# Modulation of three token blocks by three passes of rounded and remaining parts

**Profiler page.** One profiled execution on the slowest core, in us unless ns is written; L12 is line 12 of the kernel. 1 busy time (PEld: TensorE's weight loads), 2 busy tenths in 40 slices (PEclk: granted clock), 3 DMA queues, 4 the chain that ended last, 5 costly groups with the idle time before them and its releaser, 6 DMA issues.

```text
span 98.6 us, 1327 instructions
## 1 busy us (share of the span) xinstructions
PE 92.7 (94%) x417; PEld 72.6 (74%) x417; DVE 73.2 (74%) x131; ACT 67.7 (69%) x117; POOL 42.8 (43%) x43
## 2 busy tenths in 40 slices
PE   4969999999999999999999999999999999999960
PEld 3647676786788887878888888888888888888740
DVE  1268589999664999966398987699697996699630
ACT  0525766764999767766987778777887778777600
POOL 2005875598102999864505234415505134315500
PEclk9999999999999999999999999999999999999999
DMA  1889800000000000018996755555556557400203
GB/s 50 211 237 407 364 8 0 7 0 0 0 0 0 3 0 0 0 30 262 287 324 237 230 186 178 195 193 192 188 180 194 200 177 227 181 0 7 100 0 106
DMA packets 7253, 12.72 MB, mean 129 GB/s; under 512 B 944, under 2 KB 1712, under 8 KB 7248
## 3 DMA queue, kind: packets, MB, share of 16 engines
q1 hardware_dynamic: 6528, 11.77, 36.0%
q10 hardware_dynamic: 720, 0.89, 2.8%
HBM read 11.53 MB, written 1.11 MB: 128 GB/s over the span
## 4 chain that ended last, share of the span: by engine, by line
PE 85%; DMA 4%; POOL 4%; DVE 2%; ACT 1%; issue 0%; SPq 0%; DVEq 0%
PE acc_ps L562 12%; PE acc_ps L563 11%; PE acc_ps L564 11%; PE up_ps L562 11%; PE up_ps L563 11%; PE up_ps L564 11%; DMA x<-xT 4%; PE misc_ps L563 3%; PE misc_ps L562 3%; PE misc_ps L564 3%; POOL x_lo L502 2%; PE misc_ps L567 2%; POOL down_lo L502 2%; PE acc_ps L572 1%; PE acc_ps L581 1%; PE misc_ps L660 1%
## 5 line engine op out<-in xcount | busy, mean ns | idle before, releaser
L502 POOL TENSOR_TENSOR hid_lo<-hidden,hid_hi 128x512 fp32r<-128x512 f32 x20 | 25.8, 1293 | 39.6 <-ACT hid_hi L262 39.6
L562 PE MATMUL up_ps<-x_hi,up_hi 128*128 128x512 f32 (+1 forms) x54 | 22.0, 407 | 0.0
L563 PE MATMUL up_ps<-x_lo,up_hi 128*128 128x512 f32 (+1 forms) x54 | 20.9, 387 | 0.0
L564 PE MATMUL up_ps<-x_hi,up_lo 128*128 128x512 f32 (+1 forms) x54 | 20.8, 386 | 0.0
L562 PE MATMUL acc_ps<-hid_hi,down_hi 128*128 128x512 f32 x48 | 18.9, 394 | 0.1
L563 PE MATMUL acc_ps<-hid_lo,down_hi 128*128 128x512 f32 x48 | 18.9, 393 | 0.0
L564 PE MATMUL acc_ps<-hid_hi,down_lo 128*128 128x512 f32 x48 | 18.9, 393 | 0.0
L262 ACT ACTIVATE hid_hi<-hidden 128x512 fp32r<-128x512 f32 x28 | 17.5, 624 | 1.0 <-DVE hidden L338 1.0
L325 ACT ACTIVATE up_ps<-up_ps 128x512 f32<-128x512 f32 x20 | 11.6, 582 | 5.8 <-PE up_ps L564 5.8
L338 DVE TENSOR_TENSOR hidden<-activated,up_ps 128x512 f32<-128x512 f32 x16 | 10.9, 684 | 6.1 <-ACT activated L287 3.6
L287 ACT ACTIVATE activated<-up_ps 128x512 f32<-128x512 f32 x16 | 9.5, 596 | 6.8 <-PE up_ps L564 6.6
(11 more groups left out here) (99 smaller groups left out, 126.7 us busy)
## 6 DMA issues: line engine op xcount, KB each, us to landing
gate_wide<-gate_dram SPq DMA_DIRECT2D x32, 256.0 KB, 3.4
x<-xT SPq DMA_DIRECT2D x3, 256.0 KB, 6.8
outT<-xy SPq DMA_DIRECT2D x3, 256.0 KB, 3.3
up_w<-w_up SPq DMA_DIRECT2D x1, 512.0 KB, 7.2
down_w<-w_down SPq DMA_DIRECT2D x1, 512.0 KB, 7.7
x<-xT SPq DMA_DIRECT2D x2, 128.0 KB, 4.2
up_w<-w_up ACTq DMA_DIRECT2D x1, 256.0 KB, 4.8
up_w<-w_up SPq DMA_DIRECT2D x1, 256.0 KB, 6.6
```

What stands on the lines that cost most here:

```text
L502: return nc.gpsimd.tensor_tensor(out, full, upper, ALU.subtract)
L562: nc.tensor.matmul(out, w_hi, v_hi, start=first, stop=False)
L563: nc.tensor.matmul(out, w_hi, v_lo, start=False, stop=False)
L564: return nc.tensor.matmul(out, w_lo, v_hi, start=False, stop=last)
```

**Starting point.**

| | before |
|---|---|
| median of 3 runs | 101.14 us |
| profiled execution: time, span | 100.36 us, 98.6 us |
| TensorE busy, share of the span | 92.7 us, 94% |
| VectorE, ScalarE, GpSimd busy | 74%, 69%, 43% |
| share of TensorE in the chain that ended last | 85% |
| granted TensorE clock, mean | 1.0 |
| ScalarE copy of 128x512, float32 to float32r, mean of 28 | 0.624 us |

**Reference program.**

```python
def _L0_cond_ref(Efou, y, weight):                 # the modulation
    ys = y * scale
    d = jax.lax.rsqrt(jnp.einsum('bi,io->bo', ys * ys, weight * weight) + EPS)
    return jnp.einsum('bsi,io->bso', Efou * ys[:, None, :], weight) * d[:, None, :]

x = x + _L0_cond_ref(x, cond_1024, L0_cond_weight)
# then a mixture of experts on the new x, added to it:
#   shared: h = silu(x @ w1.T) * (x @ w3.T);  h @ w2.T     (2 experts of 256)
#   router: sigmoid of logits, the best two of 8, normed to gates
#   routed: gelu(x @ r_w1.T) @ r_w2.T * gate               (8 experts of 128)
x = x + (shared / 2 + routed) / 4
```

**Change tried.** The products of blocks 1 to 3 become three passes. `mod_w` is split once: ScalarE copies, GpSimd subtracts, each as the first work of its queue apart from memsets. Each `xy` block is split by a copy on ScalarE and a subtraction on VectorE, which TensorE now awaits. Block 0 stays in float32.

```diff
@@ ScalarE
+            act.wait_ge(in_mod_w, 16)
+            copy(mod_hi[:], mod_w[:]).then_inc(mod_hi_done, 1)
+
+            def xy_high(b):
+
+                if b == 1:
+                    act.wait_ge(xy_dve, 3)
+                else:
+                    act.wait_ge(xy_pool, b - 1)
+                copy(xy_hi[:, tok(b)], xy[:, tok(b)]).then_inc(xy_hi_done, 1)
...
                 copy(x1_hi[:, half(h)], x1[:, half(h)]).then_inc(x1_hi_done, 1)
+
+            xy_high(1)
...
                 nc.scalar.activation(activated[:, n % ARING, :], up_ps[:, 2 * (n % 2), :], ACT.Silu).then_inc(act_done, 1)
                 if n == 0:
+                    xy_high(2)
                     up_high(1)
...
                 elif n < NB:
                     act.wait_ge(x1_done, n + 2)
                     copy(x1_hi[:, tok(n)], x1[:, tok(n)]).then_inc(x1_hi_done, 1)
+                if n == 1:
+                    xy_high(3)
@@ VectorE
             mult(by_batch(xy[:, tok(1)]), by_batch(x[:, tok(1)]), batches(ys, BPB, BPB)).then_inc(xy_dve, 1)
+            def xy_low(b):
+
+                dve.wait_ge(xy_hi_done, b)
+                sub(xy_lo[:, tok(b)], xy[:, tok(b)], xy_hi[:, tok(b)]).then_inc(xy_lo_done, 1)
+
+            xy_low(1)
...
                 mult(hidden[:, n % RING, :], activated[:, n % ARING, :], up_ps[:, 2 * (n % 2) + 1, :]).then_inc(hidden_done, 1)
+                if n + 2 < NB:
+                    xy_low(n + 2)
                 if n + 1 < NB:
                     rescale(tok(n + 1), mod_ps[n + 1], (n + 1) * BPB, n + 3)
                     residual(tok(n + 1), mod_ps[n + 1], n + 3)
@@ GpSimd
+            pool.wait_ge(mod_hi_done, 1)
+            sub(mod_lo[:], mod_w[:], mod_hi[:]).then_inc(mod_lo_done, 1)
             pool.wait_ge(up_hi_s, 1)
@@ TensorE
             def modulated(b):
-                nc.tensor.matmul(mod_ps[b], mod_w[:], xy[:, tok(b)], start=True, stop=True).then_inc(mod_mm, 1)
+                pe.wait_ge(mod_lo_done, 1)
+                pe.wait_ge(xy_lo_done, b)
+                three_passes(mod_ps[b], mod_hi[:], mod_lo[:], xy_hi[:, tok(b)], xy_lo[:, tok(b)]).then_inc(mod_mm, 1)
...
                 if n + 1 < NB:
-                    if n == 0:
-                        pe.wait_ge(xy_dve, 3)
-                    else:
-                        pe.wait_ge(xy_pool, n)
```

More of the change, by code:

```diff
@@ L120, in build @@
         xy = sb("xy", [C, N])
+        xy_hi = sb("xy_hi", [C, N], F32R)
+        xy_lo = sb("xy_lo", [C, N], F32R)
+        mod_hi = sb("mod_hi", [C, C], F32R)
+        mod_lo = sb("mod_lo", [C, C], F32R)
         partial = sb("partial", [C, N])
@@ L186, in build @@
         xy_dve, xy_pool = sem("xy_dve"), sem("xy_pool")
+        mod_hi_done, mod_lo_done, xy_hi_done, xy_lo_done = sem("mod_hi_done"), sem("mod_lo_done"), sem("xy_hi_done"), sem("xy_lo_done")
         mod_mm, scaled_done, x1_done, x1_hi_done, x1_lo_dve, x1_lo_pool = (
```

**Predicted.** From about 9.4 to 23 us TensorE was not the only limit; VectorE became the chain after the first Silu. Rescale 2.7 us late, less 0.4 for shorter subtractions: 101.14 + 2.3 = 103.4 us, range 101.5 to 104.6.

**Outcome.** Change in run time: +2.6%.

The changed kernel takes 103.02 us, median of 4 runs (102.80 to 104.06), against 100.97 us (100.07 to 101.97), median of 4 runs, of the kernel before. The ratio is 1.026, 95% interval 1.020 to 1.033: slower by about 2.6 us by the ratio, 2.05 us by the two medians. The profiled execution took 102.89 us, with a span of 101.0 us, 2.4 us longer than before.

What follows compares the result with a forecast made beforehand.

Steps and rivals of the forecast that it cites:

- TensorE saves 0.16 us per block: Products of blocks 1 to 3: three passes take 0.70 us against 0.86 in float32, 0.5 us saved in all.
- The table load goes behind the new copy, and the first Silu starts at 12.4 us: ScalarE, block 1: Silu's table load waits behind the copy of xy, 11.1 + 1.28 us; first Silu 1.1 us late.
- From the first hidden product on, VectorE is the chain, and the late Silu is passed on to the end: VectorE from hidden 0: hidden products, subtractions, rescales and residuals run in turn after a Silu ending at 13.0 us.
- each subtraction at 1.08 us, perhaps 0.7: VectorE's subtractions splitting xy: 1.08 us each; at 0.7 us up to 0.8 us less, of which 0.4 was taken.
- the full sum: VectorE's operations from hidden 0 to hidden 2 added up: block 3's rescale at about 20.3 us, 2.7 us late.
- The passes for block 1 start at 12.2 us instead of 11.5: TensorE, block 1: xy written at 10.46 us, then copy 0.62 and subtraction up to 1.08, delaying the passes.
- The delay leads straight to the split of down_w and is kept to the end: Block 3's rescale leads to down_w's split and the first down product; TensorE, 94% busy afterwards, keeps the 2.7 us delay.

**Why the prediction was right, and where a step of it missed.**

The forecast was 103.4 us (101.5 to 104.6), slower, with the loss on VectorE; measured were 103.02 us, 1.026 times the kernel before. The main cause is the three VectorE subtractions that make the remaining part of `xy`, put into VectorE's order ahead of the rescale of block 3: with these three alone left out, and the copies kept, the kernel took 1.004 times the time of before (interval 0.999 to 1.009). The one for block 3 is the dearest: left out alone, it brought the ratio to 1.010.

- **"TensorE saves 0.16 us per block."** Right in size: three passes took 0.69 us in a kernel without the splits, against 0.86 for the float32 product. The sum of the forecast did not count on it, and nothing shows that it arrives: in that kernel, without any copy or subtraction of `xy`, the ratio was 0.997 (0.993 to 1.002), and with the splits kept and the product put back to float32 it was 1.030 (1.022 to 1.038), no better than the change as a whole.
- **"The table load goes behind the new copy, and the first Silu starts at 12.4 us."** Right: load at 11.11, Silu at 12.41. The Trainium skill, "ScalarE: Activation LUTs", "Table sets: the hidden batching unit", says that cheap functions such as copy are in every table set. The trace agrees: the copy at 10.46 runs with the table that was loaded at 4.26 us for the square root, and the next load stands only ahead of the Silu.
- **From the first hidden product on, VectorE is the chain, and the late Silu is passed on to the end.** Right for this kernel: with the load made early and the subtraction for block 1 left out, hidden 0, the rescale of block 3 and the first down product all came 0.66 to 0.67 us earlier. Two things about it were not in the forecast. The Silu's delay costs this much only with the subtractions behind it: with them gone and the load still late, hidden 0 was 1.30 us late but block 3's rescale only 0.46 us. And the Silu is not the only bound on hidden 0: with the load made early and all subtractions kept, hidden 0 started at 13.16 us and not earlier (ratio 1.023, interval 1.013 to 1.033), because VectorE was at block 1's subtraction until 13.0 us. With the subtractions gone and the load late it started at 13.16 us as well. Two bounds side by side do not add, and neither moves the start when taken away alone.
- **The step that missed: each subtraction at 1.08 us, perhaps 0.7, and nothing for a wait ahead of it.** The mean of the three was near it (0.76, 0.69 and 1.37 us, 0.94), the spread and a wait were not foreseen. The one for block 2 took 0.69 us, and VectorE was at the next instruction 0.61 us after its start, where the sum had 1.08. The one for block 3 took 1.37 us beside GpSimd's split of `x1`, behind a wait of 0.43 us for ScalarE's copy that the sum put at nothing: from hidden 1 to the rescale of block 2 went 2.39 us, where the sum had 0.7 + 1.08 = 1.78. That the full sum, before 0.4 us were taken off for shorter subtractions, put the rescale of block 3 at 20.3 us and it came at 20.10 is in part luck, as these two errors, 0.47 us too much and 0.61 us too little, ran against each other.
- **"The passes for block 1 start at 12.2 us instead of 11.5."** They started at 12.51, in the profiled execution for another reason: the subtraction was done at 11.89, but TensorE's passes of block 0 came at half pace, 0.21 us apart, up to 12.5. It did not matter, since the chain ran over ScalarE and VectorE.
- **"The delay leads straight to the split of down_w and is kept to the end."** Right: the first down product came 2.4 us later (23.23 to 25.61) and the span grew by 2.4 us. In the kernels with splits kept in part, too, ratio and start of this product move together: 23.54 us at 1.004, 24.20 at 1.010, 24.95 at 1.014, 25.61 at 1.026, and 25.82 at 1.030 with the product in float32. The kernel with the table loaded early falls out of this row (25.98 at 1.023); its trace is of a longer execution than those of its ratio.

What the 0.46 us at the rescale that are left in the kernel without subtractions are made of, the three copies or the table load, was not separated.

**What to carry to other kernels.**

Trading a slow product for faster passes also buys the work of splitting its operands, and that work lands on engines whose order counts: for 0.5 us less work on TensorE the kernel became 2 to 2.6 us longer, since the subtractions for blocks 2 and 3 stood ahead of rescales whose products were done. Whether the same subtractions behind those rescales would cost less was not tried. Before adding a small operation to an in-order engine, look at what stands behind it there and at what GpSimd does at that moment. And where taking a suspected delay away changes nothing, look for a second bound that ends at the same point before calling it harmless.

**What the runs showed of the hardware.**

- **VectorE and GpSimd hold each other up, and in the three cases here the one that started later paid.** The instructions are VectorE's subtractions of 128x512 with both inputs in SBUF, and GpSimd's multiplications and splits beside them:

| | GpSimd's instruction: start, duration in us | VectorE's subtraction: start, duration in us |
|---|---|---|
| changed kernel, block 1 | 11.3, 1.49 | 11.13, 0.76 |
| table loaded early, block 1 | 11.4, 1.04 | 11.57, 1.46 |
| changed kernel, block 3, beside the split of `x1` | 16.41, 1.29 | 16.88, 1.37 |

Hardly disturbed, the same subtraction took 0.69 us (block 2, from 13.64 us in the changed kernel, where GpSimd was idle until 14.12), and GpSimd's second multiplication took 1.04 us in the kernel before. Where VectorE paid, its subtraction ended 0.55 us after GpSimd's instruction (13.03 against 12.48, 18.25 against 17.70). So it decided between 0.76 and 1.46 us for block 1's subtraction whether GpSimd had begun its second multiplication. The Trainium skill, "GPSIMD Engine Reference", "Specifications", says that GpSimd shares its SBUF interfaces with VectorE, with contention for VectorE instructions that have two SBUF inputs. The trace agrees; the rescale, which reads one input from PSUM, took 0.69 us beside GpSimd's split of `up_w` too (14.25 us in the changed kernel).
- **The opening of the kernel runs TensorE at half pace, for a time that differs between executions, and the granted clock does not show it.** In the trace of the changed kernel, the twelve passes of 256 columns of block 0 ran 0.21 us apart, before the change 0.11 us; the granted clock of the stretch is 1.00 in both. Here are the rows before the change, then those after it:

```profile
10.12 0.28 PE L563 MATMUL up_ps<-x_lo,up_hi 128*128 128x256 f32 x1
...
10.24 0.28 PE L564 MATMUL up_ps<-x_hi,up_lo 128*128 128x256 f32 x1
```

```profile
10.19 0.41 PE L594 MATMUL up_ps<-x_lo,up_hi 128*128 128x256 f32 x1
...
10.41 0.41 PE L595 MATMUL up_ps<-x_hi,up_lo 128*128 128x256 f32 x1
```

At one column a cycle, 256 columns in 0.21 us would be the lower of TensorE's two levels, 1.2 GHz, and in 0.11 us about the upper, 2.4 GHz; this is an estimate from the rows. The work ahead of these passes was slow in both kernels: the float32 product of one half of block 0 took 1.22 us before and after the change, and 0.70 us in the execution with the product in float32, where the passes then ran 0.12 us apart. The distance of the passes fell at about 10.0 us before the change, 12.3 after it and 10.6 with the table loaded early. The float32 product in the trace of the changed kernel, then in that with the splits kept and the product in float32 throughout:

```profile
5.11 1.22 PE L614 MATMUL acc_ps<-xy,mod_w 128*128 128x256 f32 x2 [0.41 <-DVE xy L359]
```

```profile
5.24 0.70 PE L614 MATMUL acc_ps<-xy,mod_w 128*128 128x256 f32 x2 [0.54 <-DVE xy L359]
```

In the changed kernel the slow passes were hidden behind the table load: with the product in float32, where they were fast, hidden 0 started at 13.25 us against 13.04, and the span was 101.2 us against 101.0. Without copies and subtractions nothing hid them: hidden 0 started at 12.87 us, released by TensorE, where it started at 11.86 before the change. What sets the moment from one execution to the next was not tried.
